# Graph convolution: edge groups one group later, a six-part update, sources as 16-bit halves

### Which function is being tuned?

```python
h   = relu(layernorm(x))
m   = relu(bn(relu(bn(h)) @ w1 + b1))[src]               # one message for each edge
k   = (relu(edge_attr @ kw1 + kb1) @ kw2 + kb2).reshape(-1, 65, 64)
msg = einsum('ejk,ek->ej', k[:, 1:], m) + k[:, 0]
upd = segment_sum(msg * edge_weight[:, None], dst, 500)
out = x + bn(relu(bn(upd)) @ w2 + b2)
```

### What does the change do?

The first-node numbers become a third plane of the edge-end transfer, which ScalarE issues ahead of its other work. The source numbers come from the host as the low 16-bit halves and are loaded by SyncE's queue, not GpSimd's. The loop's edge groups run in groups 1 to 5 and not 0 to 4; the first update runs in six parts of three steps from group 6 on, where it ran in nine parts of two. Two warming matmuls are added, and some of the one-hots, copies and additions change places.

```diff
-UPD_PART = 2
-UPDATES = 9
+UPD_PART = 3
+UPDATES = 6
-WARM_FRONT = 26
+WARM_FRONT = 28
-SRC_AFTER = (3, 9, 17)
+SRC_BEHIND = (LEAD, LEAD + 2, LEAD + 3)
-        srcx = sb("srcx", [P, SPEC * HT * P], fp16)
-        srcb = sb("srcb", [P, FQUADS * HT * P], fp16)
-        ends = sb("ends", [P, 2, TILES], i32)
-        tile_i = sb("tile_i", [P, TILES], i32)
+        srcx = sb("srcx", [P, SPEC * HT * P], i16)
+        srcb = sb("srcb", [P, FQUADS * HT * P], i16)
+        ends = sb("ends", [P, 3, TILES], i32)
+        srce, dste, tile_i = ends[:, 0, :], ends[:, 1, :], ends[:, 2, :]
-        nid = sb("nid", [P, NC, HT * P], fp16)
+        nid = sb("nid", [P, NC, HT * P], i16)
 # SyncE
             for i in range(2 * LEAD):
                 if i == 2:
-                    sp.wait_ge(ld["src0"], 16)
+                    sp.dma_start(srcx[:], src_first.to_broadcast([P, SPEC * HT * P])).then_inc(ld["first"], 16)
+                    load_src(0)
...
+            load_src(1)
             sp.wait_ge(table_sent, 32)
             sp.dma_start(ea[:, LEAD, :], ea_t[:, LEAD * GT * P:(LEAD + 1) * GT * P]).then_inc(ea_in[0], 16)
+            load_src(2)
             for g in range(LEAD + 1, GROUPS):
...
+                if g in SRC_BEHIND:
+                    load_src(2 + SRC_BEHIND.index(g))
 # GpSimd
-            pool.dma_start(srcx[:], src_first.to_broadcast([P, SPEC * HT * P])).then_inc(ld["first"], 16)
-            load_src(0)
-            load_src(1)
...
-                    if first_sweep and qi in SRC_AFTER:
-                        load_src(2 + SRC_AFTER.index(qi))
 # ScalarE
+            act.dma_start(xs[rest], x_rows[rest]).then_inc(ld["x"], 16)
+            act.dma_start(ends[:], src_dst).then_inc(ld["ends"], 16)
             act.wait_ge(ones_ready, 1)
             nc.scalar.activation(root_of_one[:], ones[:], ACT.Sqrt)
-            act.dma_start(xs[rest], x_rows[rest]).then_inc(ld["x"], 16)
-            act.dma_start(ends[:], src_dst).then_inc(ld["ends"], 16)
-            act.dma_start(tile_i[:], tile_dst.to_broadcast([P, TILES])).then_inc(ld["tile"], 16)
...
-                group(0, first=True, edge=first_sweep, early=first_sweep)
+                group(0, first=True, early=first_sweep)
-                    with act.Fori(1, GROUPS - LEAD) as g:
+                    with act.Fori(1, GROUPS - LEAD + 1) as g:
                         group(g, edge=True)
 # VectorE
-            for k in ("ends", "tile"):
-                dve.wait_ge(ld[k], 16)
-            nc.vector.tensor_single_scalar(tpar_i[:], tile_i[:], 1, op=ALU.bitwise_and)
-            nc.vector.tensor_single_scalar(par_i[:], dste[:], 1, op=ALU.bitwise_and).then_inc(odd_ready, 1)
+            dve.wait_ge(ld["ends"], 16)
+            nc.vector.tensor_single_scalar(odd[:], ends[:, 1:3, :], 1, op=ALU.bitwise_and).then_inc(odd_ready, 1)
 # TensorE
-                                pe.wait_ge(y_rectified, g + BEFORE)
-                                pe.wait_ge(ea_in[g], 16)
+                            pe.wait_ge(y_rectified, g - 1 + BEFORE)
+                            pe.wait_ge(ea_in[g - 1], 16)
...
-                        part = (g - SETTLED) * GQ + q - 2 if updates else -1
+                        part = (g - SETTLED - 1) * GQ + q if updates else -1
...
-                        group(g, last=g == GROUPS - 1, updates=True)
+                        group(g, last=g == GROUPS - 1, edge=g <= GROUPS - LEAD, updates=True)
 # host
+    low = lambda v: np.ascontiguousarray(v).view(np.int16)[::v.itemsize // 2]
-        "src_row": src[:FQUADS * QT * P].reshape(FQUADS, 2, HT * P)[:, 1].reshape(1, -1),
+        "src_row": low(src)[:FQUADS * QT * P].reshape(FQUADS, 2, HT * P)[:, 1].reshape(1, -1),
```

More of the change, by code:

```diff
@@ L89, with gnn_kernel @@
 PARAMS = 2 * H + KH + COLS + TILES + P + NC + H
-def gnn_kernel(nc, x, src_row, src_first, src_dst, tile_dst, params, ea_t, kmat, w2t, out):
-    fp32, bf16, fp16, i32, u32 = (mybir.dt.float32, mybir.dt.bfloat16, mybir.dt.float16, mybir.dt.int32,
-                                  mybir.dt.uint32)
+def gnn_kernel(nc, x, src_row, src_first, src_dst, params, ea_t, kmat, w2t, out):
+    fp32, bf16, i16, i32, u32 = (mybir.dt.float32, mybir.dt.bfloat16, mybir.dt.int16, mybir.dt.int32,
+                                 mybir.dt.uint32)
     ALU = mybir.AluOpType
@@ L112, in gnn_kernel @@
         xs = sb("xs", [NP, 2, 2, D])
-        srcx = sb("srcx", [P, SPEC * HT * P], fp16)
-        srcb = sb("srcb", [P, FQUADS * HT * P], fp16)
-        ends = sb("ends", [P, 2, TILES], i32)
-        srce, dste = ends[:, 0, :], ends[:, 1, :]
-        tile_i = sb("tile_i", [P, TILES], i32)
+        srcx = sb("srcx", [P, SPEC * HT * P], i16)
+        srcb = sb("srcb", [P, FQUADS * HT * P], i16)
+        ends = sb("ends", [P, 3, TILES], i32)
+        srce, dste, tile_i = ends[:, 0, :], ends[:, 1, :], ends[:, 2, :]
         ea = sb("ea", [P, LEAD + 1, GT * P])
@@ L160, in gnn_kernel @@
         mtab = sb("mtab", [NP, NC, 2, P])
-        nid = sb("nid", [P, NC, HT * P], fp16)
-        par_i = sb("par_i", [P, TILES], i32)
-        tpar_i = sb("tpar_i", [P, TILES], i32)
+        nid = sb("nid", [P, NC, HT * P], i16)
+        odd = sb("odd", [P, 2, TILES], i32)
+        par_i, tpar_i = odd[:, 0, :], odd[:, 1, :]
         par = sb("par", [P, TILES, 2])
@@ L199, in gnn_kernel @@
         pa = pb("pa", [P, 4, 512])
-        ld = {k: sem("ld_" + k) for k in ("x", "first", "src0", "src1", "src2", "src3", "src4", "ends", "tile", "k", "w2", "prm",
+        ld = {k: sem("ld_" + k) for k in ("x", "first", "src0", "src1", "src2", "src3", "src4", "ends", "k", "w2", "prm",
                                           "ea_last")}
@@ L302, in _, with load_src @@
             half = GT * P // 2
+            def load_src(part):
+                cols = slice(sum(SRC_PARTS[:part]) * HT * P, sum(SRC_PARTS[:part + 1]) * HT * P)
+                sp.dma_start(srcb[:, cols], src_row[:, cols].to_broadcast([P, SRC_PARTS[part] * HT * P])
+                             ).then_inc(ld[f"src{part}"], 16)
             for i in range(2 * LEAD):
                 if i == 2:
-                    sp.wait_ge(ld["src0"], 16)
+                    sp.dma_start(srcx[:], src_first.to_broadcast([P, SPEC * HT * P])).then_inc(ld["first"], 16)
+                    load_src(0)
                 sp.dma_start(ea[:, i // 2, i % 2 * half:(i % 2 + 1) * half],
@@ L346, in _ @@
             done = [0]
-            for k in ("ends", "tile"):
-                pool.wait_ge(ld[k], 16)
+            pool.wait_ge(ld["ends"], 16)
             pool.wait_ge(odd_ready, 1)
-            step(nc.gpsimd.tensor_tensor(base_i[:], tile_i[:], tpar_i[:], ALU.subtract))
-            step(nc.gpsimd.tensor_tensor(rel_i[:], dste[:], base_i[:], ALU.subtract))
+            step(nc.gpsimd.tensor_tensor(base_i[:], tile_i, tpar_i, ALU.subtract))
+            step(nc.gpsimd.tensor_tensor(rel_i[:], dste, base_i[:], ALU.subtract))
             nc.gpsimd.tensor_copy(rel[:], rel_i[:]).then_inc(places_ready, 1)
             step(nc.gpsimd.tensor_copy(base[:], base_i[:]))
-            step(nc.gpsimd.tensor_copy(par[:, :, 1], par_i[:]))
+            step(nc.gpsimd.tensor_copy(par[:, :, 1], par_i))
             nc.gpsimd.tensor_scalar(par[:, :, 0], par[:, :, 1], -1.0, 1.0, ALU.mult, ALU.add)
-            step(nc.gpsimd.tensor_scalar(gidx[:], srce[:], 2.0, None, ALU.mult))
-            step(nc.gpsimd.tensor_tensor(gidx[:], gidx[:], par_i[:], ALU.add))
+            step(nc.gpsimd.tensor_scalar(gidx[:], srce, 2.0, None, ALU.mult))
+            step(nc.gpsimd.tensor_tensor(gidx[:], gidx[:], par_i, ALU.add))
             nc.gpsimd.tensor_scalar(half_f[:, 0:SETTLED * GT], base[0:1, 0:SETTLED * GT], 0.5, None, ALU.mult)
@@ L495, in group @@
                 def group(g, first=False, last=False, edge=False, early=False):
-                    act.wait_ge(edge_taken, 2 if early else g + BEFORE if edge else EDGE_STEPS)
+                    act.wait_ge(edge_taken, 2 if early else g - 1 + BEFORE if edge else EDGE_STEPS)
                     for q in range(GQ):
@@ L510, in group @@
                         if edge and q == 2:
-                            act.wait_ge(y_turned, g + BEFORE)
-                            rectify(g + BEFORE, g * GQ + (YQ_BEFORE + GQ), yr[:, 1], y_bank(0))
+                            act.wait_ge(y_turned, g - 1 + BEFORE)
+                            rectify(g - 1 + BEFORE, g * GQ + YQ_BEFORE, yr[:, 1], y_bank(0))
                         if edge and q == GQ - 1:
-                            store_r(g * GT + LEAD * GT, g + BEFORE)
+                            store_r(g * GT + (LEAD - 1) * GT, g - 1 + BEFORE)
                 act.wait_ge(edge_taken, 1 if first_sweep else EDGE_STEPS)
@@ L519, in sweep @@
                     take_r(q * QT, q, q, first=True)
+                place_messages(0, HT, 0, first=True)
                 if first_sweep:
@@ L524, in sweep @@
                     ins.then_inc(diag_ready, 1)
-                place_messages(0, HT, 0, first=True)
```

(48 more changed lines are left out.)

### What did one profiled run look like?

One profiled execution on the slowest core, in us unless ns is written; L12 is line 12 of the kernel. 1 busy time (PEld: TensorE's weight loads), 2 busy tenths in 40 slices (PEclk: granted clock), 3 DMA queues, 4 the chain that ended last, 5 costly groups with the idle time before them and its releaser, 6 DMA issues.

```text
span 123.5 us, 4824 instructions
## 1 busy us (share of the span) xinstructions
PE 108.6 (88%) x1655; PEld 89.5 (72%) x1655; DVE 92.2 (75%) x319; ACT 61.0 (49%) x213; POOL 74.8 (61%) x83
## 2 busy tenths in 40 slices
PE   6970799799998999999799999968999999997940
PEld 2420423686997799799779979957899899994910
DVE  6447967749896996999699699879969969674210
ACT  5953727997285356646338536743243333422020
POOL 8905700188877887887788877877887887600000
PEclk9997559999999999999999999999999999999999
DMA  3998796482995397786159751211221121200203
GB/s 104 325 282 153 209 418 208 120 328 69 203 350 193 73 327 233 171 293 247 45 127 395 135 141 52 60 43 43 56 54 49 49 65 45 61 11 0 80 14 96
DMA packets 6589, 18.30 MB, mean 148 GB/s; under 512 B 1509, under 2 KB 2149, under 8 KB 5923
## 3 DMA queue, kind: packets, MB, share of 16 engines
q1 hardware_dynamic: 3088, 10.92, 25.3%
q0 software_dynamic: 2816, 6.23, 21.1%
q10 hardware_dynamic: 658, 0.82, 2.3%
HBM read 19.16 MB, written 1.02 MB: 163 GB/s over the span
## 4 chain that ended last, share of the span: by engine, by line
PE 45%; DMA 19%; POOL 11%; issue 9%; DVE 7%; ACT 4%; DVEq 2%; ACTq 1%; POOLq 0%
PE pa L996 16%; DMA sg<-m_table,gidx 10%; POOL sg L385 10%; PE pf L963 9%; PE pr L926 7%; DMA tile_i<-in_tile_dst 6%; DVE am L708 4%; PE pr L832 4%; PE pa L999 4%; DMA m_table<-mtab 3%; PE pa L874 2%; PE pf L867 2%; DVE rhs L684 1%; PE pr L918 1%; POOL srcb L332 1%
## 5 line engine op out<-in xcount | busy, mean ns | idle before, releaser
L385 POOL DMA_INDIRECT sg<-m_table,gidx x61 | 63.0, 1033 | 27.3 <-issue 15.2
L485 ACT ACTIVATE sm<-pf,par 128x64 f32<-128x64 f32 x128 | 29.8, 317 | 40.3 <-PE pf L963 39.8
L708 DVE TENSOR_TENSOR am<-am,pa 128x140 f32 x129 | 38.2, 296 | 13.8 <-PE pa L999 7.4
L684 DVE TENSOR_TENSOR rhs<-rq,wa 128x264 f32<-128x264 f32 (+1 forms) x65 | 27.7, 429 | 1.1 <-ACT rq L471 1.1
L963 PEld LDWEIGHTS pf<-m,oh 125*128 125x128 bf16 x768 | 26.1, 100 | 3.3 <-issue 2.2
L963 PE MATMUL pf<-m,oh 125*128 125x64 bf16 x768 | 27.7, 193 | 0.8 <-DVE oh L669 0.8
L669 DVE TENSOR_TENSOR oh<-srcb,nid 125x512 bf16<-125x512 f16 (+1 forms) x60 | 26.1, 436 | 0.1
L996 PE MATMUL pa<-rhs,sg 128*128 128x132 f32 x130 | 22.5, 295 | 2.2 <-DMA sg<-m_table,gidx 1.2
L996 PE MATMUL pa<-rhs,sm 128*128 128x132 f32 x128 | 22.3, 297 | 0.6 <-ACT sm L485 0.3
L996 PEld LDWEIGHTS pa<-rhs,sg 128*128 128x128 f32 x130 | 17.1, 190 | 6.4 <-issue 4.7
L999 PEld LDWEIGHTS pa<-wsel,rq 128*128 128x128 f32 x130 | 19.7, 190 | 0.0
(11 more groups left out here) (114 smaller groups left out, 76.5 us busy)
## 6 DMA issues: line engine op xcount, KB each, us to landing
ea<-in_ea_t SPq DMA_DIRECT2D x5, 1024.0 KB, 5.3
ea<-in_ea_t SPq DMA_DIRECT2D x6, 512.0 KB, 5.9
srcb<-in_src_row POOLq DMA_DIRECT2D x3, 512.0 KB, 5.0
sg<-m_table,gidx POOLq DMA_INDIRECT x61
kbd<-in_kmat SPq DMA_DIRECT2D x3, 288.0 KB
srcb<-in_src_row POOLq DMA_DIRECT2D x2, 256.0 KB, 7.3
xs<-in_x SPq DMA_DIRECT2D x1, 448.0 KB
m_table<-mtab ACTq DMA_DIRECT2D x1, 448.0 KB
```

Of the source, the lines that this page charges most:

```text
L385: pool.indirect_dma_start(out=sg[:, slot, t, :], out_offset=None, in_=table, in_offset=bass.IndirectOffsetOnAxis(ap=gidx[:, t0 + t:t0 + t ...
L485: ins = nc.scalar.activation(sm[:, pq, t, b, :], pf[:, pq, t * H:(t + 1) * H], ACT.Copy, scale=par[:, ds(tile + t, 1), b])
L684: nc.vector.tensor_tensor(rhs[:, q % 2, at], rq[:, q % GQ, at, 0:C1].unsqueeze(3).to_broadcast([P, tiles, C1, HALVES]), wa[:, ds(t0 + h * ...
L708: nc.vector.tensor_tensor(win, win, got.rearrange("p (c a) -> p c a", a=HALVES), ALU.add).then_inc(added, 1)
```

### How long did it take before?

| what | value |
|---|---|
| median of 3 runs | 126.29 us (125.54 to 127.77) |
| profiled execution, its own time | 125.36 us |
| its span | 123.5 us |
| busy PE, VectorE, ScalarE, GpSimd | 108.6, 92.2, 61.0, 74.8 us |
| warming matmuls end, first transposes start | 8.46 us, 12.05 us |
| granted clock of TensorE, slices 4 to 7 of 40 (9.3 to 21.6 us) | 0.7, 0.5, 0.5, 0.9 |
| waits for gathers in the chain that ended last | 7.00 us from 31.79, 5.76 us from 53.47 |
| first gather issued | 24.11 us |
| second update of nodes begins | 113.23 us |

### Did it help?

Change in run time: -2.7%.

The changed kernel takes 122.38 us (122.24 to 123.02, 4 runs), the kernel before beside it 127.03 us (125.54 to 128.56, 4 runs). The ratio of the times is 0.9725, 95% interval 0.9668 to 0.9782. It compares fast runs alone, and two of the four runs of the kernel before, 127.77 and 128.56 us, were slow ones, so it is nearer to 1 than the two medians would make it.

A forecast was written before the change was run, and what follows sets the result against it. It took a single chain of waits to bound the kernel until the message table goes out, then TensorE, VectorE and GpSimd's gathers nearly level. Three gains of 1.5 us: 126.3 less 4.5, so 121.8 us, between 119.3 and 124.3.

The forecast's parts named there:

- The transfer of the edge ends: Front: first-node numbers folded into the edge-end transfer, issued first, let VectorE make scales 1.0 to 1.9 us earlier, 1.5 counted.
- The clock: Front: more warming matmuls and an earlier start hold 2.4 GHz, halving transposes and next product; 1.9 us, 1.5 counted.
- The loop: Loop: halved source loads leave the gathers' queue, recovering part of 59 missing matmuls, 3.3 us; 1.5 us counted.
- Edge groups one group later and six parts for the update: Loop and first update: these change the order, not the matmul count; counted as nothing.
- The way to the other side: VectorE: 16-bit integer comparisons at half rate cost 56 one-hots some 0.3 us each; about 132 us, slower by over 2% 0.06.

### Why was the prediction right in time and partly wrong in its reasons?

The forecast was 121.8 us (119.3 to 124.3); 122.38 us were measured. Three gains of 1.5 us each were added up. Two were there in other sizes, the third failed, and a condition of the first two was not seen. That the sum came near is partly luck: the front handed its table over 3.76 us earlier where 3.0 us were counted for it, which made up for half of what the loop did not give, and the condition happened to be met by another part of the change.

**The main cause.** The front ends earlier, because the edge ends land earlier and TensorE's clock stays up, and because SyncE no longer holds the early edge features until the first source numbers have landed (the hold, below). The kernel before with the earlier edge ends and the two warming matmuls alone took 125.14 us (ratio 0.993); the same with SyncE's wait for the first source part taken away as well took 121.91 us (0.9726, interval 0.9675 to 0.9776), which is all that the change gives. The changed kernel with only such a wait put in took 126.15 us (1.004). So the earlier front needs the release of the edge features. With the hold, 2 MB of edge features are sent from about 12 us on and run into the table write, which took 5.78 us where it otherwise takes 3.1 to 3.4 us, and TensorE waits for them. That the kernel before has this hold and still writes its table in 3.13 us fits: it hands the table over only at 19.77 us. That the release gains nothing without the front is not shown by itself, as the kernel before with the release alone was not run; the nearest kernel, the changed one with the old front, took 127.53 us (1.016, clear only in that it is no faster), and it has the changed order of copies too. The prediction read the moved source loads as a matter of the gathers and passed over the wait that fell with them.

**The transfer of the edge ends** (1.0 to 1.9 us expected, 1.5 counted; this transfer held back VectorE's work on the scales): right in mechanism, too small in size. VectorE's work on the scales starts at 7.55 us and not at 9.98 us, and the scaled inputs at 11.50 us and not at 14.07 us, 2.57 us earlier. The square root did become what is waited for, but the larger transfer did not take the 7.33 us assumed: it landed 4.4 us after its issue and was used, with no wait, at 6.71 us. It is issued second, behind a part of the inputs, at 1.42 us, which is 0.45 and not 0.6 us earlier. The square root itself is now some 0.6 us later than it need be, as ScalarE clears `am` until 7.41 us while the variances are there at 6.73 us.

**The clock** (half of the transposes and of the next product, 1.9 us, 1.5 counted): the clock did hold at 2.4 GHz, the granted clock being 1.00 from 9 to 15 us; the idle gap ahead of the transposes fell to 0.05 us, where about 1.5 us were expected. But the step that counted the transposes failed. At full clock they end at 10.89 us, ahead of VectorE's last scale factor at 11.46 us, and at half clock in the kernel before they had ended together with it, at 13.97 us: they held back next to nothing. The gain is what lies behind that point: from the scaled inputs to the handing over of the table it took 5.70 us (14.07 to 19.77) and takes 4.51 us (11.50 to 16.01), 1.19 us less. The product counted went from 1.94 to 1.30 us, not to half; the rest is the edge-feature product behind it in the chain, 1.67 us before and 1.12 us now, which was not counted. With 12 warming matmuls in place of 28 the kernel took 123.91 us, 1.5 us more than the changed kernel (0.9840 against 0.9725). There the scaled inputs began no later (11.43 us), but the same way to the table took 6.48 us at a mean granted clock of 0.55, where the kernel before had 0.66. Whether the two added warming matmuls were needed was not run. The Trainium skill, "TensorE: Matmul & The Clock Gate", part 1, has the same two states, 1.2 GHz when cold and 2.4 GHz when busy; the trace agrees: eight edge-feature matmuls of 512 columns take 1.94 us in the kernel with 12 warming matmuls and 1.07 us in the changed one.

**The loop** (1.5 us, from 59 matmuls missing in the stretches disturbed by gather waits): failed. From the first edge product to the second update it took 86.35 us and takes 85.76 us, 0.6 us less, and 85.88 us with the front changed, the hold taken away and sources and schedule as before. From the first gather it took 89.12 us and takes 89.17 us, so even the 0.6 us are no gain of the loop. The count of matmuls in a stretch measured where the loop was uneven, not what it lost in all: a wait taken out at one place came up at another (5.62 us at 60.63 us), while GpSimd issued its 61 gathers some 1.25 us or more apart. Two gather waits of 6.05 and 4.55 us, in the kernel before with the new front and no hold, left its time at the changed kernel's. Which engine sets the loop's pace was not tested.

**Lost on the way, not forecast**: of the 3.59 us by which the first gather is earlier, 0.64 us are gone at the first edge product. ScalarE now makes its four `diag` copies between the placed messages and the rectified features, where they stood ahead of both, and TensorE waits 1.70 us for the features. The changed kernel with the old front has the same wait, and from the handing over of the table to the first edge product it takes 7.91 us where the kernel before takes 7.11 us. This order was not run by itself.

**Edge groups one group later and six parts for the update** were counted as nothing. The kernel before with the new front and no hold, which has neither these nor the source halves, has the changed kernel's ratio, so together they are worth nothing that these intervals show. With the hold kept they, and the order of copies that goes with them, look worse than nothing: the changed kernel with the sources put back took 126.61 us (1.0025, 0.9968 to 1.0082), the kernel before with the new front alone 125.14 us (0.9929, 0.9889 to 0.9970). Each by itself was not run. **The way to the other side**, slower comparisons of 16-bit integers, did not come: the median one-hot of 512 columns takes 0.419 us with either type. That goes with the Trainium skill, "VectorE: DVE Perf Modes", section "Mode 2×_1P": its two results per cycle require a 16-bit type, and both types here are of that size.

### What carries over to other kernels?

When a change takes a wait out of a queue, ask what that wait kept apart: here the transfers behind it, not the wait's own subject, decided whether an earlier front was worth 0.7% or 2.7%. In a loop of several busy engines a removed stall is not a gain until the whole loop, first to last, is shorter; measure it between two fixed points. A matmul that is slow at half clock counts only if the next operation waits for it, so look for the second input before the time is booked.

### What was not expected of the hardware?

A half idle stretch of the same length cost the clock in some kernels and not in others. With 2.14 of 4 us busy, TensorE kept 2.4 GHz behind it in the changed kernel (20 to 28 us, first fence). In the changed kernel with the old front its granted clock fell to a mean of 0.58, a mix of the two levels (24 to 32 us, second fence). In the changed kernel with one wait that holds the edge features back the mean was 0.66 there, and in the one with the old source loads 0.57. Columns are the stretch, PE busy with its matmuls, clock, DMA share, GB/s. What tells the cases apart stays open.

```profile
20.00:24.00 4.00, 2.14 (x49) 1.00 0.84 295
24.00:28.00 4.00, 4.00 (x54) 1.00 0.48 168
```

```profile
24.00:28.00 4.00, 2.14 (x38) 1.00 0.94 347
28.00:32.00 4.00, 4.00 (x40) 0.58 0.38 118
```

And loads that cast 32-bit numbers to 16 bits took the DMA engines about twice as long for a byte written. In the first 24 us of the kernel before, GpSimd's queue (q0) carried only these loads, SyncE's queue (q1) plain ones. Packets of the same 2048 bytes took a median of 173 ns in the one and 84 ns in the other. The columns are packets, MB and the share of the 16 engines' time:

```profile
q1 hardware_dynamic: 1536, 4.07, 49.4%
q0 software_dynamic: 432, 0.66, 15.2%
```

A slow stretch is no sign of a cast by itself, though. From 8 to 12 us the kernel before moved 164 GB/s at a DMA share of 0.88, and the changed kernel with the old front, which casts nothing, 136 GB/s at 0.76.
